# Cross attention with its projections reassociated, and the mask added where the row extreme is taken

**Profiler page.** The page is one execution under the profiler, slowest core; times in us unless marked ns, Lnnn a source line. Parts: engine busy times, 40 slices in busy tenths (PEclk is TensorE's granted clock), DMA queues, the critical chain, the costliest instruction groups (busy, mean ns, idle before and its releaser), DMA issues. The chain is left out here.

```text
span 2065.9 us, 30819 instructions
## 1 busy us (share of the span) xinstructions
PE 1916.7 (93%) x10628; PEld 1415.7 (69%) x10628; DVE 1308.1 (63%) x3273; ACT 1032.4 (50%) x2418; POOL 147.4 (7%) x124
## 2 busy tenths in 40 slices
PE   6899999999999999999998657999998899999897
PEld 3668776877787778767876535777775566666654
DVE  5788787778887878788787584222224444444545
ACT  5676676677676767776674402222223333333311
POOL 1011101110111111011101001000000000000000
PEclk8999999999999999999998768999999999999999
DMA  2111111011011101110111004100000000000010
GB/s 84 31 17 26 33 37 28 14 34 38 14 29 33 37 15 27 34 38 12 27 26 21 31 0 151 39 0 0 0 1 21 29 13 21 13 18 13 3 54 28
DMA packets 131784, 56.31 MB, mean 27 GB/s; under 512 B 107584, under 2 KB 117152, under 8 KB 131360
## 3 DMA queue, kind: packets, MB, share of 16 engines
q1 hardware_dynamic: 131616, 54.23, 10.5%
HBM read 46.85 MB, written 7.34 MB: 26 GB/s over the span
## 5 line engine op out<-in xcount | busy, mean ns | idle before, releaser
L423 PE MATMUL ps<-xT,w_in 128*128 128x512 f32 x512 | 226.9, 601 | 14.8 <-DMA w_in<-in_w_in 7.2
L423 PEld LDWEIGHTS ps<-xT,w_in 128*128 128x128 f32 x512 | 97.6, 193 | 134.6 <-issue 126.3
L1346 PE MATMUL ps<-m_w,xT 128*128 (+1 forms) x576 | 184.6, 464 | 0.0
L1426 DVE SCALAR_TENSOR_TENSOR m_mid<-m_sg,m_comb_cur,ps 128x176 f32<-128x176 f32 x144 | 50.9, 395 | 162.9 <-PE ps L1346 162.9
L905 DVE SCALAR_TENSOR_TENSOR conv<-raw,conv_cur,conv 128x1020 f32<-128x1020 f32 (+2 forms) x96 | 121.2, 1276 | 45.6 <-ACT conv L682 43.3
L1346 PEld LDWEIGHTS ps<-m_w,xT 128*128 128x128 f32 x576 | 105.1, 192 | 47.0 <-issue 2.0
L905 DVE SCALAR_TENSOR_TENSOR vT<-raw,conv_cur,vT 128x1020 f32<-128x1020 f32 (+2 forms) x96 | 135.2, 1409 | 2.3
L1791 ACT ACTIVATE x_pT<-ps 128x512 f32<-128x512 f32 x64 | 38.2, 597 | 179.2 <-PE ps L1714 179.2
L449 PE MATMUL ps<-w_z,xT 128*128 128x256 f32 x512 | 126.4, 379 | 0.0
L1382 ACT ACTIVATE m_midT<-ps 128x384 f32<-128x384 f32 x72 | 35.4, 491 | 167.3 <-PE ps L1354 167.3
L577 PE MATMUL ps<-w_out,E 128*128 128x256 f32 x512 | 116.1, 380 | 0.0
(11 more groups left out here) (295 smaller groups left out, 4168.3 us busy)
## 6 DMA issues: line engine op xcount, KB each, us to landing
w_in<-in_w_in SPq DMA_DIRECT2D x16, 512.0 KB, 4.5
m_w<-in_m_w SPq DMA_DIRECT2D x9, 704.0 KB, 4.0
w_z<-in_w_in SPq DMA_DIRECT2D x16, 256.0 KB, 3.1
w_out<-in_w_out SPq DMA_DIRECT2D x16, 256.0 KB, 3.0
d_blocks_out<-blk_uu SPq DMA_DIRECT2D x16, 256.0 KB, 2.9
x_w_in<-in_x_w_in SPq DMA_DIRECT2D x8, 384.0 KB, 3.0
f_raw<-in_f_w SPq DMA_DIRECT2D x8, 384.0 KB, 3.1
m_w<-in_m_w SPq DMA_DIRECT2D x9, 256.0 KB, 4.0
```

Of the source, the lines that this page charges most:

```text
L423: done = pe.matmul(ps[:, 2 * (ct % 2) + h, :], w_in[:, c, ct * P:(ct + 1) * P], k.xT[:, c, h * 512:(h + 1) * 512], start=c == 0, stop=c == ...
L1346: done = pe.matmul(ps[:, 2 * half + t % 2, 0:2 * I], k.xT[:, c, t * P:(t + 1) * P], w1[:, n, c, half * 2 * I:(half + 1) * 2 * I], start=c ...
```

**Starting point.**

| | us |
|---|---|
| median of 3 runs (lowest, highest) | 2067.27 (2060.85, 2070.14) |
| the profiled execution, span | 2065.9 |
| TensorE (PE) busy | 1916.7 (93%) |
| VectorE (DVE) busy | 1308.1 (63%) |
| ScalarE (ACT) busy | 1032.4 (50%) |

**Task.**

```python
def _L1_xattn_ref(text_hidden, vision_tokens, vision_mask, Wq, Wk, Wv, Wo):
    # N_HEADS, N_KV_HEADS, HEAD_DIM = 16, 8, 128; D_TEXT, D_VISION = 256, 128
    q = (text_hidden @ Wq).reshape(B, T_text, N_HEADS, HEAD_DIM).transpose(0, 2, 1, 3)
    k = (vision_tokens @ Wk).reshape(B, T_vis, N_KV_HEADS, HEAD_DIM).transpose(0, 2, 1, 3)
    v = (vision_tokens @ Wv).reshape(B, T_vis, N_KV_HEADS, HEAD_DIM).transpose(0, 2, 1, 3)
    k = jnp.repeat(k, GROUPS, axis=1)
    v = jnp.repeat(v, GROUPS, axis=1)
    scores = jnp.einsum('bhtd,bhsd->bhts', q, k) / scale
    scores = jnp.where(vision_mask[:, None, None, :], scores, -jnp.inf)
    attn = jnp.nan_to_num(jax.nn.softmax(scores, axis=-1), nan=0.0)
    out = jnp.einsum('bhts,bhsd->bhtd', attn, v)
    out = out.transpose(0, 2, 1, 3).reshape(B, T_text, N_HEADS * HEAD_DIM)
    return out @ Wo

x = _layernorm(x + _L1_xattn_ref(x, ctx_1024, mask_BxS2_bf1, Wq, Wk, Wv, Wo), axis=-1)
```

**Patch.** Scores are formed as text (Wq Wk^T) tokens^T and outputs as (attention tokens)(Wv Wo). For each head the two small products are made on the chip, one bank for the two query heads' Wq Wk^T (four matmuls) and one for Wv Wo (one matmul); ScalarE copies both out of PSUM, and also the projected queries, which VectorE copied before. There are no key and value tiles: the transposed tokens and the tokens, the latter loaded as they are in memory, stand in for them in all heads. The one-row mask matmuls are gone; VectorE adds a penalty tile to the (negated) scores, writes the sum to SBUF and takes the row minimum in one instruction for each 128 rows, and the exponentials read SBUF. Scores therefore wait for that instruction and no longer for the exponentials. The weights of a head come in one load.

```diff
 TURNS = HK
 STEPS_OF_TURN = 4 * (TAPS - 2) + 13 + 2 + 1
 LN_EPS, RMS_EPS, L2_EPS = 1e-5, 1e-6, 1e-6
+PROJECT_AT = (1, 2, 4)
 
 
 C_ID, C_UT, C_LT, C_ONE, C_NEG, C_BD, C_MT = (n * P for n in range(7))
...
     with ExitStack() as own:
         sb = lambda n, s, dt=F32: k.sb(n, s, dt, own)
         two = lambda name, shape: [sb(f"{name}{q}", shape) for q in range(2)]
-        w_in, w_out = sb("x_w_in", [P, 2 * DH + KT * 2 * DH]), two("x_w_out", [P, GQA, D])
+        w = sb("x_w", [P, 2 * P + 2 * GQA * D])
         mask = sb("x_mask", [P, B, S], U8)
-        any_row = sb("x_any", [P, B])
-        neg, ones = sb("x_neg", [1, B, S], BF16), sb("x_ones", [1, P], BF16)
-        kT, v, qT = two("x_kT", [P, B, S]), two("x_v", [P, NT, DH]), two("x_qT", [P, GQA, B, S])
-        p = sb("x_p", [P, 2, 2, S])
+        any_row, hide = sb("x_any", [P, B]), sb("x_hide", [P, B, S])
+        ctxN = sb("x_ctxN", [P, NT, P])
+        a, out_w = sb("x_a", [P, GQA, KT, P]), two("x_out_w", [P, GQA, D])
+        qT = two("x_qT", [P, GQA, B, S])
+        hidden, p = sb("x_hidden", [P, 2, 2, S]), sb("x_p", [P, 2, 2, S])
         pT, oT = sb("x_pT", [P, 2, 2, S]), sb("x_oT", [P, B, GQA, S])
         nmax, total, scale = (sb("x_" + n, [P, 2, 2]) for n in ("nmax", "total", "scale"))
-        mask_loaded, w_loaded, wo_loaded, neg_ready = (
-            k.sem("x_" + n) for n in ("mask_loaded", "w_loaded", "wo_loaded", "neg_ready"))
-        proj_ready, kv_copied, q_copied, s_ready, max_ready, exp_ready, p_ready, turned, pT_ready, o_ready, oT_ready, \
+        mask_loaded, ctxN_loaded, w_loaded, s_seen = (
+            k.sem("x_" + n) for n in ("mask_loaded", "ctxN_loaded", "w_loaded", "s_seen"))
+        proj_ready, mixed, q_copied, s_ready, max_ready, exp_ready, p_ready, turned, pT_ready, o_ready, oT_ready, \
             y_ready, y_added = (
-                k.sem("x_" + n) for n in ("proj_ready", "kv_copied", "q_copied", "s_ready", "max_ready", "exp_ready",
+                k.sem("x_" + n) for n in ("proj_ready", "mixed", "q_copied", "s_ready", "max_ready", "exp_ready",
                                           "p_ready", "turned", "pT_ready", "o_ready", "oT_ready", "y_ready", "y_added"))
-        wk, wv = w_in[:, 0:DH], w_in[:, DH:2 * DH]
-        wq = w_in[:, 2 * DH:].rearrange("p (c n) -> p c n", c=KT)
+        wk, wv = w[:, 0:P], w[:, P:2 * P]
+        wq, wo = w[:, 2 * P:2 * P + GQA * D].rearrange("p (h n) -> p h n", h=GQA), w[:, 2 * P + GQA * D:]
         flat = lambda ap: ap.rearrange("p b s -> p (b s)")
-        ctx = flat(k.ctxT[:])
-        FIRST_BANKS, BANKS = (6, 2, 0, 4), (6, 6, 6, 6)
+        FIRST_BANKS, BANKS = (6, 2, 4), (6, 6, 6)
         two_banks = lambda at: ps[:, at:at + 2, :].rearrange("p a n -> p (a n)")
 
         def load_first(sp):
-            sp.dma_start(w_in[:], k.dram["x_w_in"][0]).then_inc(w_loaded, 16)
+            sp.dma_start(w[:], k.dram["x_w"][0]).then_inc(w_loaded, 16)
             sp.dma_start(mask[:], k.dram["mask"].partition_broadcast(P)).then_inc(mask_loaded, 16)
-            sp.dma_start(w_out[0][:], k.dram["x_w_out"][0]).then_inc(wo_loaded, 16)
+            sp.dma_start(ctxN[:], k.dram["ctx"]).then_inc(ctxN_loaded, 16)
 
         layer_norm(k, load_first)
         block = own.enter_context(nc.Block())
...
             def turn(t, q, before, after):
                 if not after:
                     return
-                sp.wait_ge(proj_ready, t * 4 + 4)
-                sp.dma_start(w_in[:], k.dram["x_w_in"][t + 1]).then_inc(w_loaded, 16)
-                if before:
-                    sp.wait_ge(y_ready, t * B)
-                sp.dma_start(w_out[1 - q][:], k.dram["x_w_out"][t + 1]).then_inc(wo_loaded, 16)
+                sp.wait_ge(proj_ready, t * 4 + 2)
+                sp.dma_start(w[:], k.dram["x_w"][t + 1]).then_inc(w_loaded, 16)
 
             turns(sp, lambda: None, turn, lambda: None)
 
         @block.tensor
         def _(pe):
-            pe.wait_ge(neg_ready, 1)
-
             def project(t, j, at):
 
                 if j == 0:
                     pe.wait_ge(w_loaded, t * 16 + 16)
-                if j == 0:
-                    for h in range(2):
-                        done = pe.matmul(ps[:, at + h, :], wk, ctx[:, h * 512:(h + 1) * 512], start=True, stop=True)
-                elif j == 1:
-                    for tile in range(NT):
-                        done = pe.matmul(two_banks(at)[:, tile * P:(tile + 1) * P], ctx[:, tile * P:(tile + 1) * P], wv,
-                                         start=True, stop=True)
+                    for h in range(GQA):
+                        for c in range(KT):
+                            done = pe.matmul(ps[:, at, (h * KT + c) * P:(h * KT + c + 1) * P], wq[:, h, c * P:(c + 1) * P], wk,
+                                             start=True, stop=True)
+                    done.then_inc(proj_ready, 1)
+                    done = pe.matmul(ps[:, at + 1, :], wv, wo, start=True, stop=True)
                 else:
                     for c in range(KT):
                         for h in range(2):
-                            done = pe.matmul(ps[:, at + h, :], wq[:, c, (j - 2) * DH:(j - 1) * DH],
+                            done = pe.matmul(ps[:, at + h, :], a[:, j - 1, c, :],
                                              k.xT[:, c, h * 512:(h + 1) * 512], start=c == 0, stop=c == KT - 1)
                 done.then_inc(proj_ready, 1)
 
...
 
                 if j == 0:
                     pe.wait_ge(q_copied, t * 2)
-                elif j < 3:
-                    pe.wait_ge(kv_copied, t * 2 + j)
+                elif j == 1:
+                    pe.wait_ge(mixed, t * 2 + 2)
                 else:
                     pe.wait_ge(q_copied, t * 2 + 1)
                 project(t, j, BANKS[j])
...
             def scores(t, q, n, peeled=False):
                 b, h = n // GQA, n % GQA
                 if not peeled:
-                    pe.wait_ge(exp_ready, t * U + n - 1)
+                    pe.wait_ge(max_ready, t * U + n - 1)
                 if n == 0:
-                    pe.wait_ge(kv_copied, t * 2 + 2)
                     pe.wait_ge(q_copied, t * 2 + 2)
                 for c in range(2):
-                    at = ps[:, n % 2, c * S:(c + 1) * S]
-                    pe.matmul(at, qT[q][:, h, b, c * P:(c + 1) * P], kT[q][:, b, :], start=True, stop=False)
-                    done = pe.matmul(at, ones[:], neg[:, b, :], start=False, stop=True)
+                    done = pe.matmul(ps[:, n % 2, c * S:(c + 1) * S], qT[q][:, h, b, c * P:(c + 1) * P], k.ctxT[:, b, :],
+                                     start=True, stop=True)
                 done.then_inc(s_ready, 1)
 
             def turn_p(t, n):
...
                 if h == 0 and not (isinstance(t, int) and t * B + b < 2):
                     pe.wait_ge(y_added, t * B + b - 1)
                 for j in range(2):
-                    done = pe.matmul(ps[:, 4 + b % 2, h * S:(h + 1) * S], v[q][:, 2 * b + j, :], pT[:, n % 2, j, :],
+                    done = pe.matmul(ps[:, 4 + b % 2, h * S:(h + 1) * S], ctxN[:, 2 * b + j, :], pT[:, n % 2, j, :],
                                      start=j == 0, stop=j == 1)
                 if h == GQA - 1:
                     done.then_inc(o_ready, 1)
 
             def project_out(t, q, b):
-                pe.wait_ge(wo_loaded, t * 16 + 16)
                 pe.wait_ge(oT_ready, t * B + b + 1)
                 for c in range(2):
                     for h in range(GQA):
-                        done = pe.matmul(ps[:, 4 + b % 2, c * D:(c + 1) * D], oT[:, b, h, c * P:(c + 1) * P], w_out[q][:, h, :],
+                        done = pe.matmul(ps[:, 4 + b % 2, c * D:(c + 1) * D], oT[:, b, h, c * P:(c + 1) * P], out_w[q][:, h, :],
                                          start=h == 0, stop=h == GQA - 1)
                 done.then_inc(y_ready, 1)
 
             def first():
-                for j in range(4):
-                    project(0, j, FIRST_BANKS[j])
+                project(0, 0, FIRST_BANKS[0])
+                pe.wait_ge(mixed, 2)
+                project(0, 1, FIRST_BANKS[1])
+                project(0, 2, FIRST_BANKS[2])
                 scores(0, 0, 0, peeled=True)
                 scores(0, 0, 1, peeled=True)
+                pe.wait_ge(ctxN_loaded, 16)
 
             def turn(t, q, before, after):
                 for n in range(U):
...
                         project_out(t, q, (n - 3) // 2)
                     elif n == 1 and before:
                         project_out(t - 1, 1 - q, B - 1)
-                    if after and 1 <= n <= 4:
-                        project_between(t + 1, n - 1)
+                    if after and n in PROJECT_AT:
+                        project_between(t + 1, PROJECT_AT.index(n))
                     turn_p(t, n)
 
             def rest():
...
 
         @block.scalar
         def _(act):
-            def copy(t, q, j, at):
-                act.wait_ge(proj_ready, t * 4 + j + 1)
```

(71 more changed lines are left out.)

**Estimate beforehand.** The prediction took TensorE to bound the cross layer: 2067 less 39 (scores) less 16 (projections) plus 10 (stall) is 2022 us, with perhaps 2 more from the first head. It forecast 2020 us, range 2006 to 2040.

**Effect.** Faster: a run takes 2.5% less time than it did.

The changed kernel takes 2015.07 us (median of 4 runs, 2008.32 to 2019.01) against 2064.49 us of the kernel before on the same chip (median of 4, 2060.85 to 2070.14): a ratio of 0.975, 95% interval 0.9722 to 0.9778. The profiled execution's span is 2017.2 us against 2065.9 us. From the issue of the mask's load to that of the next layer's first load the cross layer took 1960.97 - 1610.48 = 350.5 us before and takes 1913.82 - 1611.60 = 302.2 us after, 48.3 us less, nearly all of the 48.7 us by which the two spans differ.

A forecast was written before the change was run, and what follows sets the result against it.

The forecast's parts named there:

- TensorE alone bounds the layer: Cross layer: TensorE busy 40.00 of 40.00 us, VectorE 18.38, ScalarE 14.34; work taken from TensorE should shorten the layer.
- The scores' term: Scores without mask rows cost 0.97 us like the value matmuls, not 1.58: 0.61 us less in 64 units, 39 us.
- The projections' term: Keys (1.88 us) and values (2.05) give way to two small products: about 2.0 us less in 8 heads, 16 us.
- The wait ahead of a head's first query projection: TensorE waits for ScalarE to copy both small products: a stall of 1.2 us a head, 10 us in all.
- The price of the fused pass: VectorE's two fused passes of 256 elements, replacing one maximum of 512, take 0.4 to 0.6 us each and fit.
- The strongest way to the other side: Fused passes of 2 us each make a head 42 us, VectorE-bound, kernel about 2083 us; slower overall had chance 0.03.
- The first head: First head of the cross layer, no longer held up by the mask, may give 2 us more.

**Why the prediction was right, and which of its terms were off.**

The main cause of the measured outcome: TensorE sets the pace of the cross layer's loop, and the one-row mask matmuls cost it 0.71 us in each of 64 units (8 heads, one a turn of the loop, by 8 units). With them alone replaced by VectorE's fused pass, which adds the mask's penalty and takes the row minimum, the kernel took 2022.97 us, 40.7 less than before, where both parts together gave 49.4. With the reassociation alone (two small products of weights a head in place of keys and values) it took 2054.63 us, 9.1 less. From the layer's first score to its end, without its opening, the two parts gave 35.2 and 11.8 us of 47.0 in the profiled runs.

- That TensorE alone bounds the layer was right for the loop. In a stretch of 40.00 us it was busy for 40.00 in the kernel before and for 38.94 after the change. Twice the fused passes on VectorE left a head at 35.21 us against 35.22, and with the scores' wait for the exponentials and the query copies on VectorE kept, taking the mask matmuls away still gave 4.45 us a head, of the 6.14 (41.36 to 35.22) that the whole change gave.
- The scores' term was mis-sized. It was put at 0.61 us a unit (39 us) because the value matmuls, of the same shape, take 0.97 us. The scores without mask rows take 0.87 us against 1.58, so 0.71 us a unit, 64 x 0.71 = 45 us. The values were a poor stand-in: they take about 0.1 us more than the scores, and why is not shown. A better one stood in the same trace: the output product, four float32 matmuls of the same shape from 1776.82 to 1778.55 us, 0.43 each, which makes 0.87 for two. The Trainium skill, "FP8 and Floating Point Precision", section TensorE Precision Notes, says that a true float32 product is four passes through the array. The trace agrees: four passes of 256 columns at 2.4 GHz, a column a cycle, would be 0.427 us, an estimate from that page, and one score matmul of 256 columns measures 0.87 / 2 = 0.435 us.
- The projections' term, 2.0 us in each of 8 heads, had the right size for a head: two small products take 1.76 us where keys and values took 3.74, so 1.98. But the first head's projections stand ahead of the loop, so seven heads gave it.
- The wait ahead of a head's first query projection, for ScalarE's copies of the small products, was foreseen with its cause and put at 1.2 us in each of 8 heads. It measured 0.98 in seven, and with ScalarE copying the small products ahead of its exponentials it was gone: a head took 34.24 us in place of 35.22.
- A second wait was not foreseen: in two units of a head the values wait for the residual add of an earlier batch, which ends later than the shortened scores do (1737.69 instead of 1737.36 in one unit), 0.56 us in a head, about 4.5 us in the layer.
- The price of the fused pass was put at 0.4 to 0.6 us and measured 0.419. The strongest way to the other side, a pass of 2 us that makes VectorE the bound and the kernel about 2083 us long, would have needed nearly five times that.
- The first head was to gain about 2 us from no longer waiting for the mask. From the issue of the mask's load to the first score it took 1634.75 - 1610.48 = 24.27 us before and 1634.64 - 1611.60 = 23.04 after, 1.2 us less. The wait for the mask did go: TensorE's idle time ahead of the layer's first products was 2.71 us and is 0.71. But a wait of 0.69 us for the copies of the small products came, and the query projections took 8.92 us where they had taken 7.03, as the granted clock rose only in their course (last section).

That the total came so near was partly luck, as the errors partly cancelled: about 6 us too little gain on the scores and 3 us too much stall, against 4.5 us of unforeseen waits, 2 us too much on the projections (seven heads, not eight) and 1 us on the first head. So 47 us less was forecast, from 2067 to 2020, and 49.4 measured, from 2064.49 to 2015.07; the rest of the 5 us between forecast and result is that the kernel before came out 2.8 us lower when it was measured beside the changed one.

**What to carry to other kernels.**

Where one engine has no gap, count what leaves it, start to start, unit by unit: a small instruction repeated in every unit (two one-row mask matmuls, 0.71 us with what they do to their neighbours) can be worth more than whole projections. Take its price from several groups of equal shape that run without it, and not from one: here, for two matmuls, the values said 0.97 us and the output product 0.87, which was right. Then look for what the shortened stretch used to hide: here two waits for other engines appeared at once, and one of them left by a change of order alone.

**What the runs showed of the hardware that was not expected.**

A bf16 matmul of one row, set between float32 matmuls, costs more than its own time. With the mask kept and only the projections reassociated, it holds 0.20 us start to start (1722.26 to 1722.46), and the float32 matmul behind it takes 0.64 us (1722.46 to 1723.10) against 0.53 for the one that follows transposes (1721.73 to 1722.26); without mask rows one takes 0.435. So of the 0.71 us in a unit the two mask matmuls hold 0.41, and 0.30 is what their neighbours lose. Why a neighbour slows down is not shown by these runs.

The first head depends on when the granted clock rises. In the profiled run of the changed kernel the matmuls ahead of the first queries ran at 0.50 of full speed, which is 1.2 GHz, and 16 query records took 8.92 us; with the fused pass doubled, in the same order of work on TensorE, they ran at 1.00, 2.4 GHz, and the queries took 7.13 us. Windows view of each, first the changed kernel, then the one with the pass twice. The columns are the stretch, its length in us, the busy us (and instructions) of TensorE, of its weight loads, of VectorE, ScalarE and GpSimd, the granted clock as a share of full speed, the DMA share and GB/s:

```profile
1620.00:1624.60 4.60, 3.75 (x10) 2.21 (x10) 1.82 (x2) 1.19 (x2) 0.00 (x0) 0.50 0.00 0
1624.60:1634.60 10.00, 8.92 (x16) 3.64 (x16) 0.00 (x0) 2.05 (x2) 0.00 (x0) 0.82 0.20 66
```

```profile
1604.00:1616.00 12.00, 9.91 (x30) 4.86 (x31) 1.82 (x2) 4.07 (x5) 0.00 (x0) 1.00 0.16 55
```

In both TensorE had stood idle for about 5.5 us in the layer norm before its transposes, and in both these began slow: a granted clock of 0.50 over them in the changed kernel (1615.70 to 1619.40) and of 0.58 with the pass twice (1600.00 to 1604.00). Why it rose sooner in the one is not shown. From the mask's load to the first score that makes 23.04 against 1615.21 - 1595.80 = 19.41 us. So a few us between the totals of single runs of nearly equal kernels can come from the opening alone, and the length of a head in the loop, where the granted clock is 1.00 in every profiled run, is the better thing to compare. The Trainium skill, "TensorE: Matmul & The Clock Gate", section What's actually happening, has the throttled clock as the default state and activity as what releases it; the order of events agrees, idle time, then work at 0.50, then work at 1.00.
